# The linear product between the MLP input's transposes, W2's low parts after the activations', the mask in 64x64 tiles, layer steps written out, and indices loaded in eights

## The diff under test

TensorE transposes the first half of the MLP's input once `y(2)` is added, then does the linear attention's products, then the second half. The mask is put down by eight products of 64x64 tiles for each `pe_s` in place of four of 128x128, from a mask table laid out twice. The loops over three layers are written out on all five engines, so that their waits are against constants. GpSimd does the low parts of the next layer's W2 after the eight low parts of the activations, and no longer before them. SyncE loads eight indices at once, for four pairs.

```diff
             load_w2(sp, 0)
-            with sp.Fori(0, DEPTH - 1) as l:
+            for l in range(DEPTH - 1):
                 load_a(sp, l + 1)
                 load_w1(sp, l + 1)
                 load_vec(sp, l + 1, 0, 4 * l + 3)
...
+            def indices(first):
+
+                _, values = nc.values_load_multi_w_load_instructions(
+                    index[0:1, bass.ds(first, 8)], engines=[mybir.EngineType.SP], min_val=0, max_val=PRIMS - 1)
+                return values
+
+            def load_pair(f, g, r, ks, peel):
 
                 if not peel:
                     sp.wait_ge(big_lo, g - 3)
                     sp.wait_ge(small_lo, g - 3)
                 for j in range(2):
-                    k = sp.value_load(index[0:1, bass.ds(f * TOPK + 2 * kk + j, 1)], min_val=0, max_val=PRIMS - 1)
+                    k = ks[2 * r + j]
                     rows = slice(RANK * j, RANK * j + RANK)
                     if f == 0:
                         sp.dma_start(small_raw[:, r, :].rearrange("p (c n) -> p c n", c=DC)[:, :, rows],
@@ -308,19 +314,22 @@
                         sp.dma_start(small_raw[rows, r, :],
                                      fc2_B[bass.ds(k, 1)].rearrange("a r n -> (a r) n")).then_inc(small_loaded[r], 16)
 
+            ks = indices(0)
             for r in range(4):
                 if r == 2:
                     sp.wait_ge(xt_psum[1], 8 * DEPTH)
-                load_pair(0, r, r, r, True)
+                load_pair(0, r, r, ks, True)
             sp.wait_ge(wvo_psum, 2)
             sp.wait_ge(ctxt_psum, 4)
             sp.dma_start(x0, x_in.rearrange("b (s p) d -> p (b s) d", p=P)).then_inc(x0_loaded, 16)
             with sp.Fori(1, PAIRS // 4) as i:
+                ks = indices(8 * i)
                 for r in range(4):
-                    load_pair(0, 4 * i + r, 4 * i + r, r, False)
+                    load_pair(0, 4 * i + r, r, ks, False)
             with sp.Fori(0, PAIRS // 4) as i:
+                ks = indices(8 * i + TOPK)
                 for r in range(4):
-                    load_pair(1, PAIRS + 4 * i + r, 4 * i + r, r, False)
+                    load_pair(1, PAIRS + 4 * i + r, r, ks, False)
...
-        def split(pool, pieces, hi_sem, ready, l):
+        def split_hi(pool, pieces, hi_sem):
 
             for hi, low, src in pieces:
                 pool.tensor_tensor(hi, src, ones[:, :].broadcast_to(list(src.shape)), ALU.mult).then_inc(hi_sem, 1)
+
+        def split_lo(pool, pieces, hi_sem, ready, l):
+
             for k, (hi, low, src) in enumerate(pieces):
                 pool.wait_ge(hi_sem, len(pieces) * l + k + 1)
                 last = pool.tensor_tensor(low, src, hi.bitcast(F32), ALU.subtract)
             last.then_inc(ready, 1)
+
+        def split(pool, pieces, hi_sem, ready, l):
+            split_hi(pool, pieces, hi_sem)
+            split_lo(pool, pieces, hi_sem, ready, l)
 
...
-        def split_w2(pool, l, n=None):
+        def w2_pieces():
+            hi, low = (w2[:, i].rearrange("p c n -> p (c n)") for i in range(2))
+            return [(hi[:, a:a + TOK], low[:, a:a + TOK], raw_f[:, a:a + TOK]) for a in range(0, 2048, TOK)]
+
+        def split_w2_hi(pool, l, n=None):
             pool.wait_ge(raw_w2_loaded, 16 * (l + 1))
             if n is not None:
                 pool.wait_ge(y_psum, 4 * n + 4)
-            hi, low = (w2[:, i].rearrange("p c n -> p (c n)") for i in range(2))
-            split(pool, [(hi[:, a:a + TOK], low[:, a:a + TOK], raw_f[:, a:a + TOK]) for a in range(0, 2048, TOK)],
-                  w2_hi, w2_ready, l)
+            split_hi(pool, w2_pieces(), w2_hi)
+
+        def split_w2_lo(pool, l):
+            split_lo(pool, w2_pieces(), w2_hi, w2_ready, l)
 
...
-            for k in range(2):
-                m = mask_bf[:, k, :]
-                pool.affine_select(out=m, in_=m, compare_op=ALU.is_ge, fill=MASKED, base=0,
-                                   pattern=[[-1, P]], channel_multiplier=1).then_inc(const_step, 1)
-            pool.wait_ge(const_step, 10)
+            for twin in range(2):
+                pool.wait_ge(const_step, 8 + 4 * twin)
+                for half in range(2):
+                    for k in range(2):
+                        m = mask_bf[BUCKET * twin:BUCKET * twin + BUCKET, half, k, :]
+                        pool.affine_select(out=m, in_=m, compare_op=ALU.is_ge, fill=MASKED, base=BUCKET * half,
+                                           pattern=[[-1, P]], channel_multiplier=1).then_inc(const_step, 1)
+            pool.wait_ge(const_step, 16)
...
                 if mlp and not out:
-                    split_w2(pool, 0)
+                    split_w2_hi(pool, 0)
+                    split_w2_lo(pool, 0)
                 if p == ITEMS + 1 and attn:
-                    split_w2(pool, l + 1, n - 2)
+                    split_w2_hi(pool, l + 1, n - 2)
                 if nxt:
                     pool_rstd(pool, 0, n + 1)
                 for m in range(FC) if mlp else ():
                     if m == 4 and nxt:
                         pool_bias(pool, 0, n + 1, (p + 1) % ITEMS)
                     pool_h_lo(pool, n - 1, m)
+                if p == ITEMS + 1 and attn:
+                    split_w2_lo(pool, l + 1)
                 if nxt and not mlp:
                     pool_bias(pool, 0, n + 1, (p + 1) % ITEMS)
 
...
-            with pool.Fori(0, DEPTH - 1) as l:
+            for l in range(DEPTH - 1):
                 for p in range(2, ITEMS + 2):
...
-        def pe_xt(pe, i, n, lin=None):
-
-            pe.wait_ge(ln_ready[i], n + 1)
-            for c in range(DC):
+        def pe_xt(pe, i, n, chunks=range(DC)):
+
+            for c in chunks:
+                if c == 0:
+                    pe.wait_ge(ln_ready[i], n + 1)
                 for t in range(TILES):
-                    if lin is not None and c == DC - 1 and t == TILES - 1:
-                        pe.wait_ge(ctxn_done, lin + 1)
                     last = pe.transpose(xt_bank(i, c)[:, P * t:P * t + P], xh[i][:, t, P * c:P * c + P], ident[:, :])
...
             for h in range(NH):
-                pe.matmul(A[:, 2 + h, 0:3 * P].rearrange("p (k q) -> p k q", k=3)[:, 0:3:2, :], ident_bf[:, :],
-                          mask_bf[:, :, :], start=True, stop=False, skip_group_check=True)
+                src = slice(BUCKET * (h % 2), BUCKET * (h % 2) + BUCKET)
+                for half in range(2):
+                    dst = A[BUCKET * half:BUCKET * half + BUCKET, 2 + h, 0:3 * P]
+                    pe.matmul(dst.rearrange("p (k q) -> p k q", k=3)[:, 0:3:2, :], ident_bf[src, src],
+                              mask_bf[src, half, :, :], start=True, stop=False, skip_group_check=True)
...
                     y(3)
                 if mlp:
                     if out:
+                        pe.wait_ge(res2, RES2_0 + 4 * (n - 1) - 1)
+                    pe_xt(pe, 1, n - 1, (0,))
+                if attn:
+                    pe.wait_ge(ctxn_done, n + 1)
+                    pe_lin(pe, n)
+                if mlp:
+                    if out:
                         pe.wait_ge(res2, RES2_0 + 4 * (n - 1))
-                    pe_xt(pe, 1, n - 1, n if attn else None)
-                if attn:
-                    if not mlp:
-                        pe.wait_ge(ctxn_done, n + 1)
-                    pe_lin(pe, n)
+                    pe_xt(pe, 1, n - 1, (1,))
+                if attn:
                     pe_pt(pe, n, 0)
...
-            with pe.Fori(0, DEPTH - 1) as l:
+            for l in range(DEPTH - 1):
                 for p in range(2, ITEMS + 2):
```

More of the change, by code:

```diff
@@ L69, in build @@
         ident_bf = sb("ident_bf", [P, P], BF16)
-        mask_bf = sb("mask_bf", [P, 2, P], BF16)
+        mask_bf = sb("mask_bf", [P, 2, 2, P], BF16)
         ones = sb("ones", [P, 1])
@@ L290, in _ @@
             sp.wait_ge(index_ready, 1)
-            def load_pair(f, g, kk, r, peel):
+            def indices(first):
[3 more added lines that the diff above has]
+            def load_pair(f, g, r, ks, peel):
                 if not peel:
@@ L393, in _ @@
             pool.memset(ident_bf[:, :], 0.0).then_inc(const_step, 1)
-            pool.memset(mask_bf[:, :, :], 0.0).then_inc(const_step, 1)
+            pool.memset(mask_bf[:, :, :, :], 0.0).then_inc(const_step, 1)
             pool.memset(v8[:, :, :, :], 1.0).then_inc(const_step, 1)
@@ L813, in _ @@
             step(0, 1, out=False)
-            with dve.Fori(0, DEPTH - 1) as l:
+            for l in range(DEPTH - 1):
                 for p in range(2, ITEMS + 2):
@@ L1043, in _ @@
             step(0, 1)
-            with act.Fori(0, DEPTH - 1) as l:
+            for l in range(DEPTH - 1):
                 for p in range(2, ITEMS + 2):
```

## What the kernel has to compute

```python
def local_attn(q, k, v):                       # heads 0 to 3, windows of 128 and the one before
    dots = jnp.einsum('bwie,bwje->bwij', bq, bk2) * e ** (-0.5)
    dots = jnp.where(causal_mask | pad_mask, mask_value, dots)
    out = jnp.einsum('bwij,bwje->bwie', softmax(dots), bv2)
def causal_linear_attn(q, k, v):               # heads 4 to 7, buckets of 64
    q = softmax(q); k = elu(k) + 1
    ctx = cumsum(einsum('bhund,bhune->bhude', bk, bv)) / (k_cum[..., None] + 1e-06)
    out = einsum('bhund,bhude->bhune', bq, shifted_by_one_bucket(ctx))
for i in range(4):
    x = x + self_attention(layer_norm(x, ln1_g[i], ln1_b[i]), Wq[i], Wk[i], Wv[i], Wo[i], bo[i])
    h = layer_norm(x, ln2_g[i], ln2_b[i])
    x = x + (gelu(h @ W1[i] + b1[i]) @ W2[i] + b2[i])
...
def _compose_weight(logits, A, B):             # A: (64, d_in, 64), B: (64, 64, d_out)
    vals, idx = jax.lax.top_k(logits, 32)
    return jnp.einsum('k,kir,kro->io', softmax(vals), A[idx], B[idx])
x = _layernorm(x + ffn(x, compose(fc1), compose(fc2)))
```

## Baseline

| | |
|---|---|
| median of three runs | 1065.95 us (1065.66 to 1066.38) |
| profiled execution | 1066.43 us, its span 1064.4 us |
| mean granted TensorE clock | 0.978 |
| busy | PE 983.4 us (92%), PEld 840.3 (79%), DVE 673.8 (63%), ACT 561.9 (53%), POOL 481.3 (45%) |
| chain that ended last | PE 73%; DVE 8%; SPq 8%; issue 5%; ACT 3%; POOL 2%; DMA 1% |
| in that chain | SPq L298 2%, SPq L306 1%, SPq L308 1% |
| stages by time | steps with all three parts 110 to 785 us, primitives of the first weight 820 to 877, of the second 890 to 960 |

### Profiler output for the unedited kernel

One profiled execution on the slowest core, in us unless ns is written; L12 is line 12 of the kernel. 1 busy time (PEld: TensorE's weight loads), 2 busy tenths in 40 slices (PEclk: granted clock), 3 DMA queues, 4 the chain that ended last, 5 costly groups with the idle time before them and its releaser, 6 DMA issues.

```text
span 1064.4 us, 22474 instructions
## 1 busy us (share of the span) xinstructions
PE 983.4 (92%) x8461; PEld 840.3 (79%) x8461; DVE 673.8 (63%) x1454; ACT 561.9 (53%) x1338; POOL 481.3 (45%) x378
## 2 busy tenths in 40 slices
PE   3587999999999999999999999999999989989997
PEld 3465888888878888887888888888887759887887
DVE  2547676676867667686776768676432766657543
ACT  1426675766666576666657666665624433335210
POOL 7216455527835552784455278452416220006441
PEclk9668999999999999999999999999999999999999
DMA  6201000000300000030000002001135563640001
GB/s 189 81 1 40 2 12 6 2 17 1 120 4 6 11 2 16 2 120 3 2 16 2 16 2 80 2 6 42 29 98 141 148 158 93 145 99 1 20 20 41
DMA packets 71547, 47.71 MB, mean 45 GB/s; under 512 B 44464, under 2 KB 68112, under 8 KB 71440
## 3 DMA queue, kind: packets, MB, share of 16 engines
q1 hardware_dynamic: 71439, 46.27, 15.9%
HBM read 44.16 MB, written 2.10 MB: 43 GB/s over the span
## 4 chain that ended last, share of the span: by engine, by line
PE 73%; DVE 8%; SPq 8%; issue 5%; ACT 3%; POOL 2%; DMA 1%; POOLq 0%; DVEq 0%; ACTq 0%
PE F L1238 17%; PE F L1098 15%; PE A L1098 15%; PE A L1483 4%; PE A L1185 4%; PE A L1143 3%; PE A L1111 2%; SPq L298 2%; PE A L1202 2%; PE F L1111 2%; ACT prob L919 2%; SPq L306 1%; SPq L308 1%; PE A L1138 1%; PE A L1456 1%
## 5 line engine op out<-in xcount | busy, mean ns | idle before, releaser
L1098 PE MATMUL F<-xt,w 128*128 128x512 f32 x864 | 219.8, 403 | 4.6 <-ACT scratch L1081 3.9
L1098 PEld LDWEIGHTS F<-xt,w 128*128 128x128 f32 x864 | 158.8, 189 | 45.8 <-ACT scratch L1081 7.0
L385 POOL TENSOR_TENSOR ht<-scratch,ht 128x512 fp32r<-128x512 f32 x128 | 173.1, 1368 | 45.4 <-ACT ht L951 42.9
L1238 PE MATMUL F<-w,ht 128*128 128x256 f32 x1536 | 189.3, 282 | 2.0 <-POOL ht L385 2.0
L1238 PEld LDWEIGHTS F<-w,ht 128*128 128x128 f32 x1536 | 182.7, 188 | 7.8 <-issue 4.6
L374 POOL TENSOR_TENSOR rstd<-var,minus_half 128x4 f32<-128x4 f32 x32 | 37.6, 1174 | 225.4 <-DVE var L501 225.4
L948 ACT ACTIVATE scratch<-F,b_now 128x512 f32<-128x512 f32 x128 | 87.7, 685 | 44.4 <-PE F L1098 29.4
L1098 PE MATMUL A<-wa,xt 128*128 128x512 f32 x384 | 94.4, 402 | 3.5 <-issue 3.2
L1098 PEld LDWEIGHTS A<-wa,xt 128*128 128x128 f32 x384 | 72.4, 192 | 20.6 <-issue 3.6
L380 POOL TENSOR_TENSOR x<-x,vec_f 128x1024 f32<-128x1024 f32 x16 | 37.9, 2369 | 105.1 <-DVE scratch L514 105.1
L951 ACT ACTIVATE ht<-scratch 128x512 fp32r<-128x512 f32 x128 | 80.9, 632 | 4.1
(11 more groups left out here) (204 smaller groups left out, 2010.9 us busy)
## 6 DMA issues: line engine op xcount, KB each, us to landing
raw_f<-in_L_attn_W_dram SPq DMA_DIRECT2D x8, 1024.0 KB, 5.6
scratch<-in_L_ffn_fc_B_dram SPq DMA_DIRECT2D x32, 256.0 KB, 3.6
scratch<-in_L_ffn_fc_A_dram SPq DMA_DIRECT2D x32, 256.0 KB, 3.5
x<-in_x_dram SPq DMA_DIRECT2D x4, 512.0 KB, 7.4
raw_f<-in_L_ffn_fc_A_dram SPq DMA_DIRECT2D x32, 64.0 KB, 2.4
scratch<-in_x_dram SPq DMA_DIRECT2D x1, 2048.0 KB, 9.2
raw_f<-in_L_ffn_fc_B_dram SPq DMA_DIRECT2D x32, 64.0 KB, 3.0
out_dram<-x SPq DMA_DIRECT2D x3, 512.0 KB, 2.9
```

What stands on the lines that cost most here:

```text
L385: pool.tensor_tensor(ht[:, 1, m, :], hf[:, m % 2, :], ht[:, 0, m, :].bitcast(F32), ALU.subtract).then_inc(h_lo, 1)
L1098: last = pe.matmul(out, lhs(a, c), rhs(b, c), start=k == 0, stop=k == len(total) - 1)
L1238: last = pe.matmul(F[:, t % 2, 0:D], ht[:, a, c, P * t:P * t + P], w2[:, b, c, :], start=k == 0, stop=k == len(passes) - 1)
```

## Measured

New time over old: 0.9684, so faster.

The changed kernel took 1032.32 us (1031.39 to 1034.13) beside 1066.16 us (1065.66 to 1067.10) for the kernel before: a ratio of 0.9684, 95% interval 0.9667 to 0.970, or 33.8 us less. The prediction was 1043.5 us in a range of 1034 to 1054 us, so the direction was right and the gain half as large again as forecast.

A forecast was written before the change was run, and what follows sets the result against it. TensorE was taken to bound the layers' steps and SyncE's issue the primitives' stages. The terms, 6 + 3 + 5 + 8 + 0.5 = 22.5 us off 1066, gave 1043.5 us, range 1034 to 1054 us.

The forecast's parts named there:

- transposes: Layers' steps: four transposes and the linear product run while the last sum is made, filling TensorE's wait; 6 us back.
- loops: Layers' steps: writing them out removes two loop back edges where TensorE waits on issue; 3 us back.
- mask: 32 mask groups: overlapping 64x64 products take about 0.3 to 0.4 us a group in place of 0.53; 5 us back.
- index loads: Primitives: one load for eight indices shortens SyncE's work, TensorE becomes the bound again; 8 of 13.6 idle us back.
- W2's low parts: Next layer's W2 low parts on GpSimd: they move within GpSimd's slack; 0.5 us back.
- a later wait for the probabilities: Layers' steps, after the reordered transposes: probabilities then come late, for which 1 us of the gain was left.
- a changeover: Mask groups: included in the predicted group time of about 0.3 to 0.4 us.
- The strongest case for slower: 64x64 products don't overlap (+17 us), straight code stalls TensorE 1.6 us in 12 steps (+19); about 1088 us; slower 0.05.

## Afterwards

### Why the prediction was too small

The changed kernel took 1032.3 us where 1066.2 were measured before and 1043.5 predicted. The main cause of the gain is that two things stopped holding TensorE up. SyncE's pace in the primitives' stages: with single index loads put back alone the kernel took 1045.3 us, 13.0 us more. And the wait ahead of the MLP input's transposes: with the eight transposes together again it took 1042.0 us, 9.7 us more. All five parts acted; each of the five terms of the sum (transposes, loops, mask, index loads, W2's low parts) was mis-sized, four of them too small and the mask's too large.

- **The transposes: 6 us predicted, 10.7 by the traces, 9.7 by undoing them.** The mechanism was right. The step that failed is reading the wait's cost from its idle time, 0.52 us a step, and then taking off 1 us for a later wait for the probabilities. The idle time counts from the modelled end of the last product. From start to start the transposes come 0.67 us sooner and the whole step is 0.72 us shorter. No wait for probabilities took any of it back, and there were fifteen such places, not fourteen: the last item's transposes gained 0.67 us too.
- **The index loads: 8 of 13.6 idle us predicted, 11.8 by the traces, 13.0 by undoing them.** The mechanism was right: SyncE took about 2.0 us for each primitive with its own load. With eight loads together four pairs of the first weight take it 13.8 us in place of 16.3, and TensorE's idle time falls from 8.2 to 4.4 us in the first weight's stage and from 5.4 to 0.35 us in the second's. After the change TensorE waits for no transfer in either stage, so it did become the bound, as the prediction has it. The step that failed is the size, 8 of 13.6: a share with no row behind it. TensorE's waits for transfers before the change were 5.3 us in the first stage and 4.5 in the second, 9.8 us by the idle rows; from start to start the stages gained 5.4 and 6.5 us. The 4.4 us that stay in the first stage are four waits for VectorE, whose instruction of 1.28 us takes 3.51 beside an addition of GpSimd's; the kernel before had 2.7 us of them in the same window.
- **W2's low parts: 0.5 us predicted, 4.0 by the traces, 5.9 by undoing them.** This step was wrong: the prediction said that they move within GpSimd's slack. GpSimd had slack, but its work slowed VectorE. With the low parts made first again, VectorE's scaling instructions of 0.48 us took up to 1.6 us while GpSimd's ran (four took 3.81 us in place of 1.66), the probabilities' copies came late, and TensorE waited at three places. The Trainium skill, SBUF — State Buffer, "Who interferes with whom", says that a VectorE instruction with two SBUF inputs contends with a GpSimd instruction that reads SBUF, and that the ports they share are locked by one of them at a time. The trace agrees: the stretched lines read x and a vector from SBUF and last between one GpSimd piece (1.3 us) and a piece and their own run together, while the statistics beside them, with one SBUF input, took 1.40 us for four, as elsewhere. The kernel before showed it already: its first scaling line had a longest instruction of 1595 ns beside a median of 478, its second a median of 1510. And TensorE's waits for what they hold up, 2.1 and 0.7 us in the layers' steps, stood in its list of waits; the prediction took only the two largest. The second line is stretched in the changed kernel too (median 1506 ns, beside the activations' low parts), but there it holds up nothing that TensorE waits for. That undoing costs 5.9 us and the change gained 4.0 fits the transposes' wait: in the kernel before TensorE came to those products about 0.7 us later in the step, so it waited less for the copies (0.78 and 0.69 us of idle time at two of the places, 1.39 and 1.31 with the low parts alone first). No run undoes both.
- **The loops: 3 us predicted, 3.9 by the traces.** The step that failed is the same as with the transposes, the price read from the idle rows. Two back edges stopped TensorE for 1.8 us each from product to product and made the step 1.93 us longer, and the steps between them were as long as written-out ones; with the loops back (and the mask in 128x128 products) the kernel took 1040.8 us beside 1035.9 with those mask products alone. What stops TensorE there is not shown by an experiment. In the kernel before five packets of instructions land in the 5 us around the first back edge, and none in the same stretch after the change. The Trainium skill, Runtime: NRT & Kernel Launch, "Instruction fetch mechanics", says that a taken branch whose target isn't in the fetched pages forces a transfer before execution can go on; the packets agree with it.
- **The mask: 5 us predicted, 1.6 by the traces, 3.5 by the medians when undone.** The products do overlap: eight took 0.35 us where four took 0.53. The step that failed is that this would all stay but for a changeover counted once. About 0.1 us is lost ahead of each group, and another 0.1 in the products between the groups, so 0.10 us a step stays of 0.38. The Trainium skill, TensorEngine Tiling (Array Packing), "Key Properties", says that a change of tiling mode drains TensorE; the later start of each group agrees, and what lengthens the products between the groups stays open. The table that is laid out twice cost nothing, as predicted: it was done at 5.69 us, and GpSimd's first real input came after 6 us.
- **What the prediction had no term for: the clock, about 2.3 us in the two profiled executions.** It rose to 2.4 GHz earlier (granted 0.83 in 54 to 64 us, before 0.56), 1.5 us by the third mask group, of which 1.1 were left at the fifth. Whether the new form of the mask has a part in that stays open: in this stretch the three kernels with 128x128 mask products had 0.53 to 0.56 and the four with 64x64 had 0.66 to 0.83. And a pause of 1.96 us ahead of the last item's products was followed by full clock, where before one of 1.97 us was followed by 0.59 for 4 us, which cost 1.2 us. That one goes either way in kernels that do the same there, so it is not put down to the change.

The parts by the traces, 10.7 + 11.8 + 4.0 + 3.9 + 1.6 and the 2.3 of the clock, make 34.3 of the 34.9 us between the two spans. The parts undone one at a time add up to 37.0 us in the medians (13.0 + 5.9 + 3.5 + 4.9 + 9.7), 3.2 us more than the 33.8 measured. Some 1.9 of it is the low parts' wait, which is dearer without the transposes' one; the rest is within what executions of one kernel differ by. The strongest case for slower (1088 us: products that don't overlap, code that stalls in every written-out step) was false: the mask group takes 0.35 us, and TensorE's waits in the layers' steps are 0.5 us in all. Two of the other kernels with written-out steps show one pause of 0.45 and 0.55 us, in one step of twelve.

### What to carry to other kernels

Where one engine is the bound, price a wait by the distance of the starts around it. It also holds the overlap that neighbouring products have when nothing waits between them (0.67 us by the starts here, 0.52 by the idle row). An engine with slack can still hold up the bound one by slowing a third: before calling a move free, look at the shortest and longest duration of the instructions that run beside it, and at the small waits of the bound engine as well as the large ones. Where one engine's pace holds up the bound one, split the idle time by what ends it: the part that waits for the slow engine's transfers is what can come back, not a share of the whole.

### What the runs showed of the hardware

- A pause of about 2 us can bring TensorE to 1.2 GHz for some microseconds, or not. After 1.92 us of idle time at a loop's edge the granted clock was 0.58 for 4 us and 24 products took 7.39 us in place of 5.8; after 1.68 us at the other edge it stayed full. After the wait of 1.96 or 1.97 us ahead of the last item's products the 24 products took 7.4 us in three of the seven kernels and 6.2 in the other four (granted clock over 4 us 0.59 in the kernel before, 1.00 in the changed one).
- SyncE's eight index loads in one place took a gap of 3.4 us, at most 0.43 us each. With a load between them, one primitive's last issue and the next one's first stood 0.9 to 1.2 us apart; without one, 0.2 us.
- A VectorE instruction on two SBUF tiles of 128x256 takes 0.48 us alone and about 1.5 us beside GpSimd's subtractions of one SBUF tile from another, in every kernel here. One on 128x1024 takes 1.28 us alone and 3.51 us beside a GpSimd addition of 2.40 us.
- A switch from 128x128 to 64x64 products delays the first of them by about 0.09 us (0.43 to 0.52 us after the transposes' start).
